# A Mamba tower on one core: the norm of the step two on moves from slots 15 to 22 to slots 9 to 14

**Trace summary.** How to read it: one execution, slowest core, us unless ns; L and a number is a source line. 1 busy time by engine, 2 the same in 40 slices (tenths; PEclk the granted TensorE clock), 3 DMA queues, 4 the chain that set the end, 5 groups by cost and what they waited for, 6 DMA issues and landing times.

```text
span 12810.4 us, 204354 instructions
## 1 busy us (share of the span) xinstructions
PE 11177.2 (87%) x64152; PEld 6811.9 (53%) x64240; DVE 10340.8 (81%) x8535; ACT 9758.6 (76%) x20515; POOL 9562.7 (75%) x4813
## 2 busy tenths in 40 slices
PE   4999999999999999999999999999999999766657
PEld 2555555555555555555555555555555555422212
DVE  6888888888888888888888888888888888666666
ACT  5887888788878887888888887888788878555545
POOL 5888888888888888888888888888888888500000
PEclk7999999999999999999999999999999999878878
DMA  2111111111111111111111111111111111100000
GB/s 61 54 53 46 57 55 53 45 57 55 53 45 54 58 51 49 52 57 51 50 52 57 55 48 50 57 55 48 50 54 58 48 50 54 40 12 12 13 13 11
DMA packets 591676, 605.75 MB, mean 47 GB/s; under 512 B 47729, under 2 KB 580898, under 8 KB 590242
## 3 DMA queue, kind: packets, MB, share of 16 engines
q1 hardware_dynamic: 587554, 585.62, 14.2%
q0 software_dynamic: 3072, 6.30, 0.2%
HBM read 568.73 MB, written 10.49 MB: 45 GB/s over the span
## 4 chain that ended last, share of the span: by engine, by line
POOL 38%; issue 22%; PE 22%; DVE 13%; ACT 3%; POOLq 1%; DVEq 0%; DMA 0%; SPq 0%; ACTq 0%; another core or an unknown queue 0%
POOL state L538 30%; DVE state L965 5%; PE b_bank L1275 5%; PE y_bank L1288 4%; POOL exp_t L563 3%; POOL xn_rs L529 2%; POOL dt_w L552 2%; PE y_bank L1407 2%; DVE u_buf L928 1%; PE c_bank L1320 1%; POOL gated L545 1%; PE k_bank L1228 1%; PE f_bank L1220 1%; DVE u_buf L936 1%; ACT d_b L872 1%
## 5 line engine op out<-in xcount | busy, mean ns | idle before, releaser
L538 POOL TENSOR_TENSOR state<-state,c_bc 128x1024 f32<-128x1024 f32 x3072 | 7639.7, 2490 | 1410.3 <-DVE state L965 1393.9
L965 DVE TENSOR_TENSOR_SCAN state<-decay,b_bank 128x1024 f32<-128x1024 f32 x3072 | 6990.4, 2279 | 1709.4 <-PE b_bank L1275 1658.4
L706 ACT ACTIVATE decay<-dt_w,ea 128x508 f32<-128x508 f32 x6144 | 4025.3, 708 | 230.2 <-DVE state L965 194.7
L1275 PE MATMUL b_bank<-d_b,dtu_t 64*128 64x256 f32 x24576 | 3562.8, 409 | 385.7 <-DVE state L965 159.5
L1288 PEld LDWEIGHTS y_bank<-ident,state 128*128 128x128 f32 x24576 | 2840.4, 143 | 1254.7 <-issue 1123.5
L1288 PE MATMUL y_bank<-ident,state 128*128 128x128 f32 x24576 | 3317.3, 279 | 8.9 <-POOL state L538 7.9
L1275 PEld LDWEIGHTS b_bank<-d_b,dtu_t 64*128 64x128 f32 x24576 | 2165.2, 190 | 1089.0 <-issue 668.3
L719 ACT ACTIVATE d_b<-id,bt 128x64 f32<-128x64 f32 x8192 | 2054.8, 335 | 0.0
L1220 PE MATMUL f_bank<-xn_rs,win 96*128 96x512 f32 x1536 | 894.8, 711 | 142.8 <-POOL xn_rs L529 138.6
L1320 PE MATMUL c_bank<-gated,wbk 128*96 128x512 f32 x1536 | 722.5, 606 | 3.1 <-POOL gated L545 2.2
L647 ACT ACTIVATE exp_t<-u_buf 128x512 f32<-128x512 f32 x384 | 239.3, 623 | 637.2 <-DVE u_buf L928 637.2
(11 more groups left out here) (224 smaller groups left out, 11286.1 us busy)
## 6 DMA issues: line engine op xcount, KB each, us to landing
c_bc<-c_scratch SPq DMA_DIRECT2D x1024, 512.0 KB, 3.6
win<-in_w_in_dram SPq DMA_DIRECT2D x16, 576.8 KB, 4.3
c_scratch<-bct SPq DMA_DIRECT2D x512, 8.0 KB, 1.5
wbk<-in_w_back_dram SPq DMA_DIRECT2D x16, 288.0 KB, 4.2
xn_rs<-dt_w SPq DMA_DIRECT2D x32, 128.0 KB, 2.2
xn_rs<-state SPq DMA_DIRECT2D x32, 128.0 KB, 2.3
xn_rs<-win SPq DMA_DIRECT2D x32, 128.0 KB, 2.3
h_scratch<-c_bc SPq DMA_DIRECT2D x4, 768.0 KB, 3.4
```

The source lines that it names most:

```text
L538: pool.tensor_tensor(s_j, s_j, c_bc[:, QN * q:QN * q + QN, 2 * S * pr:2 * S * (pr + 1)].rearrange("p n (b t) -> p b n t", b=2), ALU.mult). ...
L706: act.activation(decay[:, grp % 3, :, n, 1:S], nd[:, :, 1:S], ACT.Exp, scale=ea[:, a:a + 1]).then_inc(decay_full, 1)
L965: dve.tensor_tensor_scan(state[:, j % RS, :, :, :].rearrange("p a n t -> p (a n t)"), decay[:, j // 2 % 3, 2 * pr:2 * pr + 2, :, :].rearra ...
L1275: ins = pe.matmul(out_v, dtu_t[rows, i, 2 * pr + h, :], d_b[rows, pr, h, QN * q:QN * q + QN, :], start=True, stop=True)
```

**Old kernel.**

| what | value |
|---|---|
| median of 3 runs | 12812.32 us (12810.07 to 12816.03) |
| profiled execution, time / span | 12812.37 us / 12810.4 us |
| busy: PE, DVE, ACT, POOL | 87%, 81%, 76%, 75% of the span |
| chain of waits, by engine | POOL 38%, issue 22%, PE 22%, DVE 13%, ACT 3% |
| PE waiting for the scaled input of in_proj, 1000 to 11000 us | 120.2 us in 59 waits, in 117 steps |
| norm of one step: square (ACT), sum (PE, 4 matmuls), logarithm (ACT) | 1.04, 1.96, 0.69 us |
| exponent (ACT), two weighings (ACT), scaling (POOL) | 0.63, 1.32, 2.35 us |
| load of `win` | 576.8 KB, 4.3 us to landing |

**Task.**

```python
def mamba_layer(x, p):
    in_w, cw, cb, xp_w, dtw, dtb, a_log, dp, ow, nw = p
    h = rmsnorm(x, nw)                       # x * rsqrt(mean(x*x) + 1e-5) * nw
    u, z = jnp.split(jnp.einsum('blh,ch->blc', h, in_w), 2, axis=-1)
    u = silu(causal_conv(u, cw, cb))         # 4 taps
    dt_r, Bm, Cm = split(jnp.einsum('bli,ci->blc', u, xp_w))
    dt = softplus(jnp.einsum('blr,ir->bli', dt_r, dtw) + dtb)
    A = -jnp.exp(a_log)
    y = selective_scan(u, dt, A, Bm, Cm, dp) # h = exp(dt A) h + dt u B; y = C h + D u
    y = y * silu(z)
    return x + jnp.einsum('bli,hi->blh', y, ow)
```

**Change tried.** The norm's sum (`norm_sum`) goes from slot 15 to slot 9 and from `k_bank` to `c_bank`, which in_proj's third u block uses until its taps are done. Logarithm and exponent (`ln_square`, `inverse_rms`) go from slot 16 to slot 10, weighing (`weigh_x`) from 18 to 13 and GpSimd's `scale_x` from 22 to 14. The wait for the in_proj weights moves from `inverse_rms` to slot 13, and their load is issued ahead of the stores of C. The waits that guarded `k_bank` go, and `dt_proj` gets one that guards `c_bank`.

```diff
-        NORM_BANK = k_bank
+        NORM_BANK = c_bank
...
             def spread_c(f, first=False, next_layer=None, back_layer=None):
+                if next_layer is not None:
+                    sp.wait_ge(z_ready, f.count(IB, IB))
+                    load_in(next_layer)
                 sp.wait_ge(hi_ready, f.count(2, 1))
...
-                if next_layer is not None:
-                    sp.wait_ge(z_ready, f.count(IB, IB))
-                    load_in(next_layer)
...
-                    if norm and j == 22:
+                    if norm and j == 14:
                         scale_x(h)
...
             def inverse_rms(fi):
                 act.wait_ge(ln_ready, fi.count(1, 1))
-                act.wait_ge(ww_in, fi.layers(16))
...
                         if j in (12, 13, 14):
+                            if norm and j == 13:
+                                act.wait_ge(ww_in, h.layers(16))
                             abs_relu(f, j - 12)
...
-                    if norm and j == 16:
-                        ln_square(h)
                     if front and j == 16:
                         soft_ln(f)
-                    if norm and j == 16:
+                    if norm and j == 10:
+                        ln_square(h)
                         inverse_rms(h)
-                    if norm and j == 18:
+                    if norm and j == 13:
                         weigh_x(h)
...
-                    pe.wait_ge(rel_ready, fi.plus(-1).count(IB, 2))
+                    pe.wait_ge(tap_done, fi.plus(-1).count(IB * (KC - 1), IB * (KC - 1)))
...
-                    pe.wait_ge(ln_ready, fi.count(1, 1))
...
-            def dt_proj(fi, m):
+            def dt_proj(fi, m, norm=True):
                 if m == 0:
+                    if norm:
+                        pe.wait_ge(ln_ready, fi.count(1, 2))
...
-                if m == 0 and norm:
-                    pe.wait_ge(ln_ready, fi.count(1, 2))
...
-                    if norm and j == 15:
-                        norm_sum(h)
...
                     if j >= 2:
                         sum_states(g, j - 2)
                     elif not first:
                         sum_states(b, SLOTS + j - 2)
+                    if norm and j == 9:
+                        norm_sum(h)
```

More of the change, by code:

```diff
@@ L786, in _ @@
             ln_square(p)
+            act.wait_ge(ww_in, p.layers(16))
             inverse_rms(p)
@@ L794, in _ @@
             square(p.plus(1))
+            ln_square(p.plus(1))
+            inverse_rms(p.plus(1))
             take_x_proj(p)
@@ L799, in _ @@
             soft_exp(p)
-            ln_square(p.plus(1))
             soft_ln(p)
-            inverse_rms(p.plus(1))
             weigh_x(p.plus(1))
@@ L1247, in dt_proj, with turn_dtu @@
                           ).then_inc(f_full, 1)
-            def turn_dtu(fi, m, norm=True):
+            def turn_dtu(fi, m):
                 pe.wait_ge(dtu_ready, fi.count(IB, m + 1))
-                if m == 0 and norm:
-                    pe.wait_ge(ln_ready, fi.count(1, 2))
                 if m == 1:
@@ L1338, in step @@
                         if j == 11:
-                            dt_proj(f, 0)
+                            dt_proj(f, 0, norm)
                         if j == 12:
@@ L1355, in step @@
                     if front and j >= 21:
-                        turn_dtu(f, j - 21, norm)
+                        turn_dtu(f, j - 21)
                     if j >= 2:
@@ L1365, in _ @@
                 in_proj(p, m)
+            norm_sum(p.plus(1))
             x_proj(p)
@@ L1370, in _ @@
             dt_proj(p, 2)
-            norm_sum(p.plus(1))
             for m in range(IB):
```

**Predicted.** Bound by a TensorE, ScalarE and VectorE exchange in slots 10 to 16, then GpSimd. About 3.5 us, less 2.4 every second step, is 2.3 a step, 290 over 126 steps, taken as 250: 13060 us, range 12790 to 13290.

**After the run.** New time over old: 1.0591, so slower.

The changed kernel takes 13566.3 us (median of 4 runs, 13560.25 to 13581.16) against 12811.19 us for the kernel before: ratio 1.0591, 95% interval 1.0573 to 1.0610. It is 755 us slower, about 5.9 us in each of the tower's 128 steps.

A forecast was written before the change was run, and what follows sets the result against it.

The forecast's parts named there:

- The lateness in slots 9 to 12: Slot 10: ScalarE's tables, logarithm and exponent, 3.9 us, plus some wait, make x_proj's result some 4.4 us late, holding scans.
- slot 16 gives back the sum's 1.96 us and the wait of 0.95 us: With the norm's sum gone from slot 16's stretch, its 1.96 us and a wait of 0.95 us come back.
- about 3.5: Lateness in us left at the start of the GpSimd stretch, after slot 16's return.
- 1.3 us more of the softplus chain: Weighing x in slot 13 adds 1.3 us to the softplus chain.
- The edge of the step: in_proj's 2.05 us wait and slower matmuls go, about 2.4 us in every second step; nothing at the loop's edge.
- The strongest way to the other side: Lateness absorbed before slot 16, input's wait gone in both steps: 126 times 1.2 us go, 12660 us; faster had 0.14.

**Why the prediction was wrong.**

The forecast was 13060 us, slower by 250; measured were 13566 us, slower by 755. The direction was right, the size was three times too small, and the time lies outside the range of 12790 to 13290.

The main cause of the outcome is the norm's work put into slots 9 to 12, where x_proj's result is on the path. With the scaling and the weighing back in their old slots, and the sum, the logarithm and the exponent still in slots 9 and 10, the kernel took 13453 us against 12796. With the sum's wait for the square and ScalarE's two table loads taken out in addition (the sum over a tile that is long ready, logarithm and exponent replaced by copies, so that the norm is not worked out), it took 12856 us. So 597 us hang on these two waits and on the lower clock that goes with the first. The scaling and the weighing add the second cause, the longer `less`.

- **The lateness in slots 9 to 12: right in size, half right in mechanism.** The prediction had x_proj's result taken 4.4 us late, for ScalarE's 3.9 us of table, logarithm, table and exponent "plus some wait". Measured from the start of scan 10 it is taken 4.9 us later on the mean, and scans 10 to 15 take 4.9 us more: 3.9 in the 56 steps of 126 at full clock, and up to 6.4 in the others. But ScalarE is one of two holds of nearly the same length. TensorE waits 2.4 us for the square, does the 1.96 us sum and only then x_proj. At full clock ScalarE is the later one, by 1.0 us; in the 70 steps at a lower clock TensorE is, and ScalarE waits for it. Without the table loads the kernel took 13448 us, because ScalarE then waited for x_proj; without the wait for the square it took 13782 us, because dt_proj then waited 3.17 us for ScalarE. Only both together gave the time back.
- **The step that failed: "slot 16 gives back the sum's 1.96 us and the wait of 0.95 us".** About 2.9 us a step were booked as a return there. With `less` at its old 1.73 us and the sum gone from slot 15, scans 15 to 16 took 4.8 us as before and the rest of the step 24.9 instead of 25.3 us: some 0.5 us came back. In the trace of before the sum (from 4177.99) stands behind the drive that scan 16 waits for (from 4176.93), and the next drive waits for the end of that scan, so the sum held neither. Further on GpSimd was busy 18.94 of 19 us, and a matmul that leaves doesn't shorten that. The prediction's own terms didn't add up here either: 4.4 + 1.3 - 1.96 - 0.95 is 2.8 us, not the "about 3.5" that went into its sum.
- **What was put at nothing: `less`.** The prediction moved GpSimd's scaling to slot 14 without a price. But GpSimd's time there is VectorE's too: `less` reads two SBUF operands, and it got longer wherever GpSimd had started first. It went from 1.73 to 5.6 us, and scans 15 to 16 from 4.8 to 8.1 us, 3.3 us a step. Putting the scaling back alone brought `less` only to 3.8 us. For the weighing, which the prediction counted as 1.3 us more of the softplus chain, made ScalarE 0.27 us late, and GpSimd's next instruction won the start by 0.18 us. With the weighing put back too `less` was 1.73 us, and 196 us came off. The Trainium skill's page "SBUF — State Buffer", section "Who interferes with whom", states that a VectorE instruction with two SBUF inputs contends with a GpSimd instruction that reads SBUF; its section "SBUF: two separate sides" states that whichever starts first gets the shared ports for the whole instruction. The traces agree, both ways: where `less` started 0.18 us behind GpSimd's multiplication it took 3.80 us and the multiplication 2.37; where it started 0.16 us ahead, it took 1.73 us and the multiplication 3.79.
- **The edge of the step: right in kind, somewhat more in size.** 2.4 us in every second step were forecast, and nothing in the other, where the loop's edge holds TensorE. Scans 0 to 10 take 3.3 us less in the one (39.1 to 35.8) and 0.2 less in the other (41.0 to 40.8).
- **The strongest way to the other side** (the lateness absorbed before slot 16) had no support: against scan 10, scan 15 came at least 3.8 us late in each of the 126 steps.

In the sum: forecast were 3.5 us a step at the start of GpSimd's stretch, less 1.2 at the edge, so 2.3. Measured were 4.9 and 3.3, less 1.7 and 0.5, so 5.9.

The granted clock has a part that stays open. In the changed kernel it is lower in slots 9 to 12 of 70 steps of 126, behind the same idle 2.4 us as in the others. With the scaling back in slot 22 it is lower in 101 of 126, again behind 2.4 us, and the sum's matmuls took 923 ns on the mean, against 786 in the changed kernel and 592 at full clock. Why it fell in some steps and not in others no run shows. What goes with it can be estimated from the steps at full clock: with scaling and weighing in their old slots these took 18.8 us between scans 10 and 15, in 29 steps, and all steps 20.3 on the mean, so some 190 of the 597 us.

**What to carry to other kernels.**

Before work is moved into a stretch, list every engine's chain there with its slack, not only the busiest one's: here two chains of nearly the same length hid each other, so a trial that removed one of them looked useless or harmful. Idle time of GpSimd is no place for free work next to VectorE instructions with two SBUF operands; look at which of the two starts first, and by how much, ahead of moving either. And count a removed instruction as a gain only where its engine sets the pace of that stretch.

**What the runs showed of the hardware.**

- A waiting VectorE instruction isn't served between two GpSimd instructions that follow each other at once: `less` started at 4090.99 us while one ran (until 4092.72), a second followed at 4092.68, and `less` ended 1.62 us after that one's end, 5.65 us in all instead of 1.73. It was so in every step of the loop. In the run with the scaling in slot 17 an operation of 0.66 us took 4.09 us the same way.
- It works the other way too: with `less` started 0.16 us ahead, GpSimd's multiplication took 3.79 us instead of 2.37.
- A delay of 0.27 us on ScalarE became 2.07 us on VectorE (3.80 us instead of 1.73), for it turned round the order of two starts, from 0.16 us ahead to 0.18 us behind; 1.4 us of it came through to the step.
- Idle stretches of TensorE of the same 2.4 us, in every step, were followed by stretches at 1.2 GHz in 70 steps of 126, and in the kernel that scales in slot 22 in 101. With idle stretches of 3.17 us the clock was below full in all 126.
- Taking a wait of 2.4 us away from TensorE cost 216 us: the idle time came back as 3.17 us in another place, with slower matmuls behind it, and the mean granted clock over the profiled run fell from 0.932 to 0.912.
